# Moving the inversion of the softmax sums and one gated eviction from VectorE to ScalarE in two attention stages

## What was changed

In l0a and l2x (`rel is None`) the reciprocal of the sums leaves DVE: ACT computes it as exp(-ln(sum)) with two activations on 128 x 16 elements, in its step right behind the evacuation of unit m+1, for unit m+2. In l2x the first source's context is evicted with its gate and bias by ACT, at the end of ACT's step, and no longer by DVE. The table of functions preloaded in these stages is the one that holds both Ln and Exp.

```diff
@@ scalar engine @@
+                def invert_sums(it, m):
+                    n = unit(it, m)
+                    act.wait_ge(sum_ready, count(n + 1))
+                    nc.scalar.activation(small[:, 2, m % 4], small[:, 1, m % 4], ACT.Ln).then_inc(logged, 1)
+                    act.wait_ge(logged, count(n + 1))
+                    nc.scalar.activation(small[:, 2, m % 4], small[:, 2, m % 4], ACT.Exp, scale=-1.0).then_inc(r_ready, 1)
+
+                def gated_context(it, m, j):
+                    act.wait_ge(o_mm, count(group(it, j)))
+                    act.wait_ge(pv_mm, count(unit(it, m) + 1))
+                    nc.scalar.activation(cf[:, :], k.bank(1), ACT.Identity, scale=gates[:, 1:2], bias=gates[:, 4:5]).then_inc(c_read, 1)
...
-                if rel is None:
-                    nc.scalar.preload_act_table(ACT.Exp)
-                else:
-                    nc.scalar.preload_act_table_set("natural_log_exp_and_others")
+                nc.scalar.preload_act_table_set("natural_log_exp_and_others")
...
                 exp(0, 1)
+                if rel is None:
+                    invert_sums(0, 0)
                 exp(0, 2)
+                if rel is None:
+                    invert_sums(0, 1)
                 evacuate(0, 0)
+                if gated:
+                    act.wait_ge(gate_step, count(5))
 
                 def step(it, m, j, u):
                     if more(it, m + 3):
                         exp(it, m + 3)
                     if more(it, m + 1):
                         evacuate(it, m + 1)
+                    if rel is None and more(it, m + 2):
+                        invert_sums(it, m + 2)
                     if u == 0:
                         value(it, j, 1)
...
+                    if u == TPG - 1 and gated and j % ns == 0:
+                        gated_context(it, m, j)
@@ vector engine @@
                     nc.vector.tensor_reduce(small[:, 1, m % 4], prob[:, m % 4], AX.X, ALU.add).then_inc(sum_ready, 1)
-                    dve.wait_ge(sum_ready, count(n + 1))
-                    nc.vector.reciprocal(small[:, 2, m % 4], small[:, 1, m % 4]).then_inc(r_ready, 1)
...
-                    elif j % ns == 0:
-                        nc.vector.tensor_scalar(cf[:, :], k.bank(1), a, context_bias, ALU.mult, ALU.add).then_inc(c_read, 1)
...
-                    if u == TPG - 1 or rel is not None and u == 1:
+                    if u == TPG - 1 and not (gated and j % ns == 0) or rel is not None and u == 1:
                         context(it, m, j)
```

More of the change, by code:

```diff
@@ L296, in softmax_attention @@
                 "zeroed@pool q_mm@pe q_sb@act k_mm@pe k_sb@act staged@pool v_mm@pe v_sb@act s_mm@pe max_ready@dve s_read@dve centred@dve e_ready@act sum_ready@dve "
-                "r_ready@dve p_ready@pool t_mm@pe pt_sb@act pv_mm@pe c_read@dve c_ready@dve o_mm@pe x_done@dve offset@act bias_cast@pool logged@act d_ready@act c_raw@dve selecting@pool").split()])
+                f"r_ready@act p_ready@pool t_mm@pe pt_sb@act pv_mm@pe c_read@{'act' if gated else 'dve'} c_ready@dve o_mm@pe x_done@dve offset@act bias_cast@pool logged@act d_ready@act c_raw@dve selecting@pool").split()])
         if rel is not None:
```

## The computation

```python
# layer 0, self-attention
scores = where(causal, -inf, q @ k.T) + alibi
w = softmax(scores / sqrt(DH), axis=-1)
ctx = einsum('bhqk,bhkd->bqhd', w, v)
x = x + ctx @ W_proj + b_proj

# layer 2, attention to two sources
p  = softmax((q @ k.T) * scale, axis=-1);   h_main = p @ v
pa = softmax((q @ ka.T) * scale, axis=-1);  h_aux  = pa @ va
gate = sigmoid(g)                           # one for each head
x = x + (h_main * (1 - gate) + h_aux * gate) @ Wo + bo
```

## The kernel as it stood

| | |
|---|---|
| time, median of 3 runs | 2551.05 us (2547.35 to 2552.07) |
| profiled execution: its own time | 2541.72 us |
| profiled execution: span of the trace | 2539.9 us, 45253 instructions |
| busy over the span | PE 2174.5 us (86%), DVE 1535.1 (60%), ACT 1107.2 (44%), POOL 369.5 (15%) |
| l0a: first to last Exp on ACT | from 47.3 to 181.7 us |
| l2x: first to last Exp on ACT | from 1123.2 to 1381.4 us |

### Its profile

How to read it: one execution, slowest core, us unless ns; L and a number is a source line. 1 busy time by engine, 2 the same in 40 slices (tenths; PEclk the granted TensorE clock), 3 DMA queues, 4 the chain that set the end, 5 groups by cost and what they waited for, 6 DMA issues and landing times. The chain is left out here.

```text
span 2539.9 us, 45253 instructions
## 1 busy us (share of the span) xinstructions
PE 2174.5 (86%) x16226; PEld 1216.7 (48%) x16226; DVE 1535.1 (60%) x2058; ACT 1107.2 (44%) x1821; POOL 369.5 (15%) x336
## 2 busy tenths in 40 slices
PE   5998888896886978968887799999798768899999
PEld 2665335533664337636665444444363464344443
DVE  4986247765883352859998355555552585655555
ACT  4764456413763353657776322222544414322222
POOL 1440011010101001015554000000001202300000
PEclk8999899997997987979999799999999867999999
DMA  4000000055436300000000111111100000233333
GB/s 196 2 2 5 0 0 2 1 175 174 113 89 86 115 1 1 0 1 2 2 3 2 25 52 49 50 50 42 56 1 0 1 0 0 54 104 107 107 104 91
DMA packets 66384, 118.34 MB, mean 47 GB/s; under 512 B 23184, under 2 KB 23184, under 8 KB 65552
## 3 DMA queue, kind: packets, MB, share of 16 engines
q1 hardware_dynamic: 66256, 116.50, 15.7%
HBM read 97.01 MB, written 19.46 MB: 46 GB/s over the span
## 5 line engine op out<-in xcount | busy, mean ns | idle before, releaser
L930 PE MATMUL banks<-h_normed,weights_experts 128*128 (+1 forms) x512 | 264.2, 598 | 8.4 <-PEq L1087 8.4
L933 PE MATMUL banks<-h_normed,weights_experts 128*128 (+1 forms) x512 | 263.2, 596 | 0.0
L966 ACT ACTIVATE l2f_activated<-banks 128x512 f32<-128x512 f32 x128 | 76.4, 597 | 259.7 <-PE banks L930 259.7
L966 ACT ACTIVATE l3f_activated<-banks 128x512 f32<-128x512 f32 x128 | 76.4, 597 | 258.8 <-PE banks L930 258.8
L1010 DVE TENSOR_TENSOR l2f_multiplied<-l2f_activated,banks 128x512 f32<-128x512 f32 x128 | 87.9, 687 | 148.5 <-PE banks L933 148.5
L1010 DVE TENSOR_TENSOR l3f_multiplied<-l3f_activated,banks 128x512 f32<-128x512 f32 x128 | 87.9, 687 | 146.9 <-PE banks L933 146.9
L930 PEld LDWEIGHTS banks<-h_normed,weights_experts 128*128 128x128 f32 x512 | 97.9, 192 | 131.5 <-issue 131.5
L933 PEld LDWEIGHTS banks<-h_normed,weights_experts 128*128 128x128 f32 x512 | 98.0, 191 | 124.0 <-issue 124.0
L369 POOL TENSOR_TENSOR l2x_probs<-l2x_probs,l2x_small 128x1024 f32<-128x1024 f32 x64 | 121.8, 1904 | 137.4 <-DVE l2x_small L668 137.4
L158 PE MATMUL banks<-x_residual,weights_first 128*128 128x512 f32 (+1 forms) x192 | 109.1, 676 | 37.3 <-DMA weights_first<-packed_first 11.3
L939 PE MATMUL banks<-l3f_hidden,weights_experts 128*128 128x512 f32 x256 | 131.5, 595 | 5.4 <-DVE l3f_hidden L1017 5.4
(11 more groups left out here) (485 smaller groups left out, 4558.6 us busy)
## 6 DMA issues: line engine op xcount, KB each, us to landing
l3f_gates_spread<-l3f_gate_rows SPq DMA_DIRECT2D x128, 256.0 KB, 3.5
relative_scores<-l1r_rows SPq DMA_DIRECT2D x64, 256.0 KB, 3.9
l1x_rel<-relative_scores SPq DMA_DIRECT2D x64, 256.0 KB, 3.9
l2f_gates_spread<-l2f_gate_rows SPq DMA_DIRECT2D x64, 256.0 KB, 3.4
l1f_gates_spread<-l1f_gate_rows SPq DMA_DIRECT2D x64, 128.0 KB, 3.0
weights_shared<-packed_shared SPq DMA_DIRECT2D x1, 4255.0 KB, 23.4
l2k_toeplitz<-l2k_rows SPq DMA_DIRECT2D x2, 2048.0 KB, 23.3
weights_experts<-packed_l3f SPq DMA_DIRECT2D x1, 3472.0 KB, 11.1
```

The source lines that it names most:

```text
L930: m = nc.tensor.matmul(k.bank(i % 2), w1, hg)
L933: nc.tensor.matmul(k.bank(2 + i % 2), w3, hg).then_inc(rest_mm, 1)
L966: ins = nc.scalar.activation(a[:, i % 2], k.bank(i % 2), func)
```

## Measured

Change in run time: +2.5%.

| | before | changed |
|---|---|---|
| median | 2550.16 us (4 runs, 2547.35 to 2552.07) | 2612.16 us (4 runs, 2610.78 to 2618.44) |
| profiled execution: own time, span | 2541.72, 2539.9 us | 2610.78, 2609.0 us |
| DVE busy over the span | 1535.1 us | 1514.0 us |
| ACT busy over the span | 1107.2 us | 1145.7 us |

The changed kernel is 62.0 us slower: ratio 1.0249, 95% interval 1.0229 to 1.0269. The change took work off DVE and the program became slower; the measured time lies in the predicted range, 13 us above the likeliest value.

What follows compares the result with a forecast made beforehand. A 4.67 us per-unit loop through ACT, POOL and PE was taken to bound l2x and l0a: 37 plus 12 us, less about 1 us for stage ends, on 2551 gave 2599 us, range 2583 to 2614.

Steps and rivals of the forecast that it cites:

- VectorE (DVE) is the limit where the change acts: In a 240 us stretch of l2x, DVE was busy 230.9 us, ACT 172.5 and POOL 128.0, so DVE was the limit.
- If nothing else became the limit, 30.4 us would be the gain: Reciprocal (0.25 us, 96 times) and eight evictions of 0.80 us leave DVE, 30.4 us off if nothing else limits.
- strongest other case: POOL's results are wanted later, DVE stays the limit, 30.4 us come off, giving 2521 us; chance of faster 0.06.
- A ring of 4.67 us closes and sets the pace: In l2x and l0a, evacuation, two activations, POOL and transposes (4.42 us) plus handoffs take 4.67 us per unit, above both periods.
- The handoffs: Four handoffs between the engines' steps in each unit of l2x and l0a, estimated at 0.25 us together.
- VectorE's relief becomes idle time: In l2x and l0a, the work taken off DVE turns into waiting, since 4.67 us per unit exceeds both periods.
- The rest of ScalarE's step just fits beside the ring: ACT's other work per unit falls into the 3 us in which POOL and PE work, and just fits.
- 37 us in layer 2 and 12 us in layer 0: Loss from longer units: 64 x (4.67 - 4.09) = 37 us in l2x, 32 x (4.67 - 4.30) = 12 us in l0a.
- a few us: Possible addition of a few us if a lower TensorE clock lengthens the transposes; a shorter handoff takes off as much.
- A stretch at a lower TensorE clock lengthens the transposes in the ring: A lower TensorE clock makes the eight transposes per unit (1.09 us) longer, and may add a few us.

## Review

### Why the prediction was right, and where its sum was short

**The main cause.** The change made the kernel 62 us slower (2550.2 to 2612.2) because ScalarE's inversion of unit m+2 stands in its in-order queue behind the evacuation of unit m+1. Evacuation, Ln, Exp, GpSimd's multiplication, TensorE's eight transposes and the next evacuation form a ring that goes round once per unit. It takes 4.60 us, and the units had come every 4.09 us in the attention of layer 2 and every 4.30 us in that of layer 0. With the two calls of ScalarE's step exchanged, and nothing else, the kernel took 2553.8 us, the time before the change within 0.2%. With one more activation inside the ring it took 2643.1 us, with the same activation outside 2614.1 us.

**"VectorE (DVE) is the limit where the change acts": right for layer 2, only half for layer 0.** VectorE was busy 230.9 of 240 us in layer 2's attention. In layer 0's, TensorE was busy 114.1 of 120 us and VectorE 112.5, so two engines were near their limit and the prediction named one.

**"If nothing else became the limit, 30.4 us would be the gain": not reached in any run.** With the ring opened, VectorE still relieved of everything, the time was 2553.8 us, no gain. With the eviction alone moved, layer 2's attention was 5.0 us shorter in the trace and the kernel's time 2547.0 us, not told apart from before. The work taken off VectorE was 30.4 us; no more than about 5 us of it showed in the length of a stage. With the ring opened, VectorE's uninterrupted units in layer 2 took 3.52 us in place of 3.75, but it then waited 1.8 us in eight units for TensorE, and they took 31.7 us together in place of 32.1. That order of ScalarE's calls has a dependence of its own, as the evacuation waits behind VectorE's sum; whether another order gains more, no run shows. The prediction's strongest other case was that the ring stays open and all 30.4 us come off, 2521 us: with the ring opened the time was 2554 us.

**"A ring of 4.67 us closes and sets the pace": right.** The instructions of the ring last 1.01, 0.22, 0.22, 1.90 and 1.06 us, 4.41 together, where 4.42 was forecast. The handoffs take 4.60 - 4.41 = 0.19 us, where 0.25 was estimated. The forecast set its ring against the mean interval of layer 2's stage, 4.09 us; at the full granted clock the units had come every 4.01 us. So the loss per unit there is 0.59 us where 0.58 was forecast, because two errors of 0.07 and 0.08 us cancel. One of the handoffs is negative: Ln starts at 1217.46 us, 0.10 us before the evacuation's end at 1217.56 in the changed kernel's timeline. The Trainium skill, "ScalarE: Activation LUTs", section "What ACT_TABLE_LOAD costs", has back-to-back activations overlap by about 93 ns, and this trace agrees with 0.10 us; it gives 186 ns plus 0.833 ns per element for an activation with immediate scale and bias, 0.20 us for 16 elements by estimate, and the trace has 0.216 us.

**"VectorE's relief becomes idle time": right.** Its busy share in layer 2's attention fell from 96% to 78%, and it now waits for scores.

**"The rest of ScalarE's step just fits beside the ring": right.** In a step with the gated eviction ScalarE is idle 0.29 us before the evacuation.

**"37 us in layer 2 and 12 us in layer 0": the term that was mis-sized.** They were 46.3 and 16.4 us. The ring itself gives 63 x 4.60 - 257.8 = 32.0 us and 31 x 4.60 - 133.4 = 9.2 us, 41.2 together, less than forecast. The prediction left the rest, 21.5 us, at "a few us", for a lower TensorE clock alone:

- The beginning of each stage: the interval between the second and the third normalisation is 8.96 and 9.54 us, so 4.4 and 4.9 us above the ring, 9.3 us together. Counted from unit 0, TensorE's scores of unit 4 wait there for VectorE's subtraction of unit 3 (2.70 us in layer 2) and stand ahead of the transposes of unit 1 in its queue; these then take 1.97 us at the lower granted clock in place of 1.06. The next inversion has to wait for all that.
- Stretches in the middle: about 10 us of layer 2's attention are intervals above 4.60 us (11.0 us, less 1.1 by which the first interval is shorter), of two kinds. At two places, 16 units apart, TensorE stands still for 2.8 to 2.9 us before its scores though it waits for nothing that the profile shows; such halts of 2.7 and 2.5 us are in the kernel before too, at the same two places of TensorE's queue (the second fence below). The others coincide with stretches at half the granted clock (1.2 GHz in place of 2.4), in which the eight products of one value step take 2.08 us in place of 1.16.

The two kinds in the changed kernel's timeline:

```profile
1249.27 1.16 PE L477 MATMUL banks<-weights_shared,l2x_source_twice 128*128 128x128 f32 x8
1253.36 0.73 PE L414 MATMUL banks<-l2x_keys_spread,l2x_queries_spread 32*128 32x128 f32 x16 [2.92 <-issue]
...
1268.01 1.07 PE L425 MATMUL banks<-weights_first,l2x_probs 128*128 128x128 f32 x8 [2.26 <-POOL l2x_probs L369]
...
1269.91 2.08 PE L477 MATMUL banks<-weights_shared,l2x_source_twice 128*128 128x128 f32 x8
```

And the two halts in the kernel before. Units of the same place in the turn of eight come every 3.75 us there; around the halts two successive intervals were 5.49 and 4.47 us, then 4.83 and 4.35, so 2.5 and 1.7 us were lost, 4.1 together. In the ring they are 6.39 and 4.76, then 7.65 and 5.00, in place of 4.60, 5.4 us together, the second with a stretch at the lower clock. So the halts are for the most part no cost of the ring; the stretches at half the granted clock are what the middle of the stage hardly had before (granted clock 0.96 in place of 0.99):

```profile
1218.34 1.19 PE L414 MATMUL banks<-l2x_keys_spread,l2x_queries_spread 32*128 32x128 f32 x16 [2.72 <-issue]
...
1284.89 0.73 PE L414 MATMUL banks<-l2x_keys_spread,l2x_queries_spread 32*128 32x128 f32 x16 [2.51 <-issue]
```

The remaining 2.3 us are in layer 0, where the steps that hold most of TensorE's work take 4.73 and 4.78 us in place of 4.60, and two late ones 4.98 and 5.47, less 0.7 us by which the first interval is shorter. The parts: 41.2 + 9.3 + 9.9 + 2.3 = 62.7 us between the first and last normalisations of both stages, beside 62.0 us of the medians.

**That the range held was close, and partly luck.** The ring was forecast about 7 us too dear (48 us against 41.2) and the rest some 20 us too cheap. The first error offset part of the second, and the median of 2612.2 us lies only 1.8 us below the range's upper end of 2614. The mechanism owes nothing to that luck: the runs with the inversion ahead of the evacuation and with the added activation show it.

**"A stretch at a lower TensorE clock lengthens the transposes in the ring": right in kind.** That the lower clock comes from TensorE's new idle time was only thought of afterwards, and it is not shown: with three additional transposes in TensorE's waits the granted clock over 273 us was 0.97 in place of 0.96. That kernel took 2604.0 us, 7 to 8 us less than the changed one; it isn't settled how much of that is due to the clock, and about 3 us of it come from intervals of 4.54 us in place of 4.60.

### What to carry to other kernels

Before work moves to an engine with spare time, write down what that engine's queue has ahead of it, and follow the path from there back to the same place one unit later: if the sum of that ring is above the present period, the engine with spare time will slow the kernel, whatever the busy shares say. Here the same two small activations cost about 60 us behind the evacuation (2612 or 2613 us) and nothing ahead of it (2554 us). And check the second-busiest engine of the very stretch before counting the relief of the busiest as a gain: in layer 0's attention, with TensorE at 95% beside VectorE at 94%, no run gained any time.

### What was not expected of the hardware

The handoff from GpSimd to TensorE came in two lengths. In the changed kernel the transposes mostly start 0.15 us after GpSimd's end. With three additional transposes put between TensorE's two waits (for the evacuation of the unit ahead, then for GpSimd's result) they start after 0.05 to 0.06 us, and most intervals of the ring are 4.54 us in place of 4.60. It is not a matter of how long TensorE had been idle: with the three transposes the handoff was 0.05 us after 0.63 us of idleness and also after 1.69 us, and without them, in the same kernel, 0.15 us after 0.63 us. Twice the changed kernel has the short one too (intervals of 4.54 us), with nothing added. No run shows the reason.

And TensorE halts for 2.5 to 2.9 us for no wait that the profile shows, at the same two places of its queue in layer 2's attention, 16 units apart, in both kernels. It cost 2.5 and 1.7 us in the kernel before, 2.0 us in the ring at the full clock and 3.5 us where the clock fell with it.
